# The one-hot matrices of the second edge-summing pass: made by ScalarE instead of VectorE

## The chip, the cores and the metric

The kernel runs on one core of a Trainium2 chip. The metric is the device time of one execution, in microseconds (us). TensorE multiplies, VectorE and ScalarE work elementwise, GpSimd here mostly issues indirect transfers (gathers), and SyncE issues plain transfers; the five run side by side and meet at semaphores. In the rows PE is TensorE, PEld its loading of weights, DVE VectorE, ACT ScalarE, POOL GpSimd and SP SyncE; a q behind the name is the engine's sequencer.

## The reference

Two layers of a graph network over 6250 nodes of 256 features and 100000 edges. The first layer is relational, and this case is about it:

```
h = max(layernorm(x), 0)
proj_f[r, n] = h[n] @ Wf[r]          # 16 relations; the same with Wb for the way back
m_forward[d]  = mean over edges into d   of (proj_f[type, src] + forward_bias)
m_backward[s] = mean over edges out of s of (proj_b[type, dst] + backward_bias)
x = x + 2 * h @ loop_weight + self_bias + m_forward + m_backward
```

The second layer is attention with 8 heads over the same edges: a softmax over the edges into each node, then the weighted sum of the sources' rows.

## The kernel before

Nodes stand in 49 blocks of 128, one node to a partition. A first stage (up to some 870 us) normalises x, multiplies each block with all 16 relations' forward weights and writes the products to a table in HBM, one row per pair of node and relation; meanwhile VectorE sorts the edges twice, by destination and by source, and pads them so that 832 tiles of 128 edges (T = 832) belong to one block each. Padding edges get the place 1000 (NOWHERE), which matches no node.

Then come two summing passes of 832 tiles each, the forward pass (890 to 2004 us) and the backward pass (to 3123 us). For each tile GpSimd issues one gather (line 542) that fetches the 128 table rows of its edges into one of 16 slots of `rows`. TensorE multiplies the tile's one-hot matrix (128 edges by 128 nodes, in one of 16 slots of `oh`) with those rows into one of four PSUM banks (line 875, two instructions per tile in the trace). VectorE adds the bank to the sum of the tile's block (line 1282). In the forward pass TensorE also makes the backward table between the tiles (line 866). In the first 49 of the 52 turns of the backward pass, 16 tiles each, VectorE also folds one block's forward mean into x by two instructions (`mean_of`, lines 1267 and 1268).

One-hots are made in halves of 8 tiles. `one_hots` (line 1253) is one VectorE instruction of 128x1024 elements that compares a row of 0 to 127 with each edge's place in its block. VectorE makes those of half n + 1 ahead of its adds of half n, into the other half of `oh`; its last add of half n - 1 tells that this half of `oh` is free. TensorE waits for them at the first tile of each half (line 872).

GpSimd copies eight row numbers at a time to `idxst` (line 534). Ahead of every fourth gather it waits until the tile 13 places back, counted from the first gather of the four, has been multiplied (line 540), so it runs at most 16 tiles ahead. `agg_done` counts multiplied tiles and starts at 16 (RING); `acc_free` counts adds and starts at 4.

ScalarE has nothing in the backward pass but one clearing of `acch` (line 692), which waits for the 49 folded means. In the attention stage later it makes one-hots in another way (lines 725 to 733): eight `Square` instructions with minus the place as bias, which give the squared distance, and one `Relu` over the half, max(0, 1 - 2 * square), which is 1 at distance zero and 0 elsewhere.

Of the kernel before, what the change touches and what calls it, by code (L numbers as in the profile page):

```python
# [10 lines left out]
ALU = mybir.AluOpType  # L11
ACT = mybir.ActivationFunctionType
# [83 lines left out]
def build(nc, x, src, dst, typ, wf, wb, wloop, bf, bb, bself, w1, att_src, att_dst, b1, out):  # L96
# [8 lines left out]
    T = -(-(E // P + NB) // 32) * 32  # L105
    assert T <= COLS
    HALF = 8
    TQ = T // 16
    IT2 = T // 16
    HALVES = T // HALF  # L110
# [19 lines left out]
    with ExitStack() as ctx:  # L130
        def sb(name, shape, dt):
            return ctx.enter_context(nc.sbuf_tensor(name, shape, dt))

        def sem(name):
            return ctx.enter_context(nc.semaphore(name))
# [22 lines left out]
        iota_row = sb("iota_row", [P, P], F16)  # L158
# [5 lines left out]
        ones32 = sb("ones32", [P, P], F32)  # L164
# [12 lines left out]
        oh, at = carve(at, [16, P], F32)  # L177
# [3 lines left out]
        for s in range(2):  # L181
            v, at = carve(at, [EW], F16)
# [5 lines left out]
        for i in range(2):  # L188
            v, _ = carve(at, [COLS], F32)
            keys.append(v)  # L190
            v, at = carve(at, [COLS], I32)
# [45 lines left out]
        sloc = [sb(f"sloc{s}", [P, T], F16) for s in range(2)]  # L237
# [13 lines left out]
        xh = sb("xh", [P, 2, D], F32)  # L251
        hT = sb("hT", [P, 2, 2, P], F32)
        wl = sb("wl", [P, 2, D], F32)
        bias_rows = sb("bias_rows", [P, 4, D], F32)
        adst = wl[:, :, :].rearrange("p c o -> p (c o)")[:, 0:NB * H]
        w1x = sb("w1x", [P, 2, DH + H], F32)
        att_rows = sb("att_rows", [P, 2, D], F32)
# [48 lines left out]
        ast_free = sem("ast_free")  # L306
        oh_ready = sem("oh_ready")
        agg_done = sem("agg_done")
        acc_free = sem("acc_free")
        gid_ready = sem("gid_ready")  # L310
        gid_T = sem("gid_T")
# [58 lines left out]
        RING = 16  # L370
# [238 lines left out]
        def _(act):  # L609
# [78 lines left out]
            act.wait_ge(rel_psum, 16 * NB)  # L688
            nc.scalar.memzero(accb).then_inc(accb_zero, 1)

            act.wait_ge(accf_folded, 1)
            nc.scalar.memzero(acch).then_inc(acch_zero, 1)  # L692

# [91 lines left out]
        def _(pe):  # L785
# [76 lines left out]
            def relations(it, g):  # L862
                n = 8 * (NB + it) + g
                pe.wait_ge(rel_copied, n - 1)
                for c in range(2):
                    mm = nc.tensor.matmul(bank[g % 2][:, :], hT[:, 0, c, :], wrel[:, 2 * g:2 * g + 2, c, :], start=(c == 0), stop=(c == 1))  # L866
                mm.then_inc(rel_psum, 1)

            def sum_tiles(k, it, nodes):
                for u in range(16):  # L870
                    if u % HALF == 0:
                        pe.wait_ge(oh_ready, 2 * (k * IT2 + it) + u // HALF + 1)
                    pe.wait_ge(gathered[u], 16 * (k * IT2 + it + 1))
                    pe.wait_ge(acc_free, 16 * (k * IT2 + it) + u + 1)
                    nc.tensor.matmul(bank[4 + u % 4][:, 0:DA], oh[:, u, :], rows[:, u, 0:DA], start=True, stop=True).then_inc(agg_done, 1)  # L875
                    if nodes and u == 1:
                        pe.wait_ge(hT_again, it + 2)
                    if nodes and u % 2:
                        relations(it, u // 2)
# [5 lines left out]
            with pe.Fori(0, NB) as it:  # L885
                sum_tiles(0, it, True)
            with pe.Fori(NB, IT2) as it:
                sum_tiles(0, it, False)
            with pe.Fori(0, IT2) as it:
                sum_tiles(1, it, False)  # L890
# [115 lines left out]
        def _(dve):  # L1006
            V = nc.vector
            link = Link(dve, dv)
# [242 lines left out]
            def one_hots(s, n, slot):  # L1251
                at = sloc[s][:, bass.ds(n * HALF, HALF)].unsqueeze(2).to_broadcast([P, HALF, P])
                V.tensor_tensor(slot, iota_row[:, :].unsqueeze(1).to_broadcast([P, HALF, P]), at, ALU.is_equal).then_inc(oh_ready, 1)  # L1253

            def blocks_of(s, t):
                return load_blocks(mybir.EngineType.DVE, s, t)
# [13 lines left out]
            def sum_tiles(s, total, it, last):  # L1270
                for h in range(2):
                    n = 2 * it + h
                    if not (last and h):
                        one_hots(s, n + 1, oh[:, (1 - h) * HALF:(2 - h) * HALF, :])
                    blks = blocks_of(s, n * HALF)
                    for u in range(HALF):
                        tg = s * T + n * HALF + u
                        a = total[:, bass.ds(blks[u] * DA, DA)]
                        dve.wait_ge(agg_done, RING + tg + 1)

                        dve.wait_ge(acc_free, 4 + tg)
                        V.tensor_tensor(a, a, bank[4 + u % 4][:, 0:DA], ALU.add).then_inc(acc_free, 1)  # L1282
# [3 lines left out]
            with dve.Fori(0, IT2 - 1) as it:  # L1286
                sum_tiles(0, accf, it, False)
            sum_tiles(0, accf, IT2 - 1, True)
            dve.wait_ge(acc_free, 4 + T)
            degrees(0, accf)  # L1290

            dve.wait_ge(accb_zero, 1)
            one_hots(1, 0, oh[:, 0:HALF, :])
            with dve.Fori(0, NB) as it:
                link.loop(it, 2)
                mean_of(0, accf, it)
                sum_tiles(1, accb, it, False)
# [226 lines left out]
```

## Time and profile before

| | us |
|---|---|
| time, median of 3 runs | 4661.19 (4658.56 to 4666.02) |
| the profiled execution: its time | 4661.45 |
| its span, first to last instruction | 4659.4 |
| first stage with the sort | to about 880 |
| forward pass, first gather to last add | 889.5 to 2004.2 |
| backward pass, first gather to last add | 1991.6 to 3123.1 |
| normalising, node rows, attention, output | 3123 to 4659 |

A row of a timeline reads: start, duration, engine, line, operation, output <- input, count, and in brackets the engine's idle time before it and what ended that. A row of groups reads: line, engine, operation, tiles, shapes, count, then busy time and the mean of one in ns, then idle time ahead and what ended it.

### The profile page before, as it was taken

How to read it: one execution, taken by the hardware profiler on the slowest of the kernel's cores; microseconds unless marked ns; L12 is line 12 of the kernel's file. 1: busy time of each engine (PE TensorE's matmuls, PEld its weight loads, DVE VectorE, ACT ScalarE, POOL GpSimd, SP SyncE). 2: the span in 40 equal slices, each digit the busy share in tenths (PEclk: the TensorE clock that was granted, in tenths of full speed). 3: DMA queues.
4: the chain of work that ended last, by engine and by line, in shares of the span. 5: the costliest groups of instructions: out<-in, count | busy, mean ns of one | idle time of the engine just before them, and what ended most of it. 6: DMA issues, size and time to landing. Idle time of an engine off the chain costs nothing.

```text
span 4659.4 us, 56522 instructions
## 1 busy us (share of the span) xinstructions
PE 3789.5 (81%) x11150; PEld 2130.1 (46%) x11151; DVE 2582.7 (55%) x5471; ACT 1283.8 (28%) x2543; POOL 2748.8 (59%) x2913
## 2 busy tenths in 40 slices
PE   6899899899999999878888888765677667667773
PEld 2444444455555555433333333324455445445452
DVE  7668675144444444444444444446566666666667
ACT  2553333222222222200000000003454544444442
POOL 1000000277777777777777777777766666666662
PEclk9999999999999999965555555658676776776766
DMA  6233233566666666643333333342433334344353
GB/s 193 107 145 139 108 130 145 186 203 205 204 205 204 205 204 205 169 102 97 97 97 98 98 97 98 98 70 95 123 114 106 112 110 110 108 112 112 105 111 85
DMA packets 244687, 618.61 MB, mean 133 GB/s; under 512 B 55093, under 2 KB 107465, under 8 KB 244546
## 3 DMA queue, kind: packets, MB, share of 16 engines
q0 software_dynamic: 119808, 330.72, 27.6%
q1 hardware_dynamic: 124738, 286.52, 17.1%
q14 instruction: 115, 0.94, 0.1%
q8 instruction: 26, 0.43, 0.0%
HBM read 388.98 MB, written 228.06 MB: 132 GB/s over the span
## 4 chain that ended last, share of the span: by engine, by line
PE 48%; POOL 16%; issue 15%; DVE 12%; DVEq 3%; DMA 3%; SPq 1%; ACT 1%; POOLq 0%; ACTq 0%
PE bank L866 15%; POOL arena L542 13%; PE bank L813 10%; PE bank L959 9%; PE bank L875 8%; PE bank L921 4%; DVE arena L1087 2%; DMA arena<-table,idxst 2%; DVE arena L1427 2%; DVE arena L1088 2%; DVEq L376 2%; POOL xin L555 1%; POOL xr L557 1%; PE bank L822 1%; DVE wreg L1367 1%
## 5 line engine op out<-in xcount | busy, mean ns | idle before, releaser
L542 POOL DMA_INDIRECT arena<-table,idxst x1664 | 1696.1, 1019 | 480.9 <-issue 402.3
L875 PE MATMUL bank<-arena 128*128 128x257 f32 x3328 | 1366.4, 527 | 240.0 <-DMA arena<-table,idxst 148.7
L875 PEld LDWEIGHTS bank<-arena 128*128 128x128 f32 x3328 | 716.3, 244 | 992.4 <-issue 472.4
L866 PE MATMUL bank<-wreg,hT 128*128 128x512 f32 x1568 | 742.3, 596 | 9.8 <-ACT hT L678 9.8
L813 PE MATMUL bank<-wreg,hT 128*128 128x512 f32 x1568 | 705.4, 603 | 19.3 <-ACT wreg L625 18.7
L1282 DVE TENSOR_TENSOR arena<-arena,bank 128x257 f32 x832 | 352.2, 423 | 642.8 <-PE bank L875 583.6
L1282 DVE TENSOR_TENSOR wreg<-wreg,bank 128x257 f32 x832 | 352.0, 423 | 570.7 <-PE bank L875 525.7
L530 POOL COPY idxst<-sidx 128x8 int32<-128x8 int32 x2 | 0.4, 194 | 874.2 <-DMA table<-wreg 874.2
L1427 DVE TENSOR_TENSOR arena<-arena,bank 128x264 f32 x832 | 355.8, 428 | 206.2 <-PE bank L959 114.5
L813 PEld LDWEIGHTS bank<-wreg,hT 128*128 128x128 f32 x1568 | 300.2, 194 | 359.1 <-issue 354.4
L684 ACT COPY wreg<-bank 128x512 f32<-128x512 f32 x392 | 229.6, 586 | 793.0 <-PE bank L866 793.0
L586 POOL DMA_INDIRECT arena<-gtab,idxst x288 | 297.3, 1032 | 181.9 <-PE bank L959 111.5
L866 PEld LDWEIGHTS bank<-wreg,hT 128*128 128x128 f32 x1568 | 294.4, 190 | 235.3 <-issue 187.9
L625 ACT COPY wreg<-bank 128x512 f32<-128x512 f32 x392 | 229.3, 585 | 468.1 <-PE bank L813 443.7
L586 POOL DMA_INDIRECT wreg<-gtab,idxst x272 | 282.5, 1039 | 124.2 <-issue 73.1
L586 POOL DMA_INDIRECT xr<-gtab,idxst x272 | 279.2, 1026 | 119.8 <-issue 72.2
L692 ACT ACTIVATE arena<-arena 128x12936 uint32<-128x12936 uint32 x1 | 11.0, 10983 | 1093.2 <-DVEq L1299 1093.2
L959 PE MATMUL bank<-arena 128*128 128x264 f32 x576 | 229.5, 550 | 63.1 <-DVE arena L1420 59.3
L921 PEld LDWEIGHTS bank<-wl,wreg 128*128 128x128 f32 x1664 | 232.1, 222 | 70.0 <-issue 67.8
L1253 DVE TENSOR_TENSOR arena<-iota_row,sloc 128x1024 f32<-128x1024 f16 x208 | 254.4, 1223 | 14.9 <-DVE xr L1268 7.9
L921 PE MATMUL bank<-wl,wreg 128*128 x1664 | 234.7, 277 | 31.2 <-issue 30.6
L729 ACT ACTIVATE arena<-iota_row,sidx 128x128 f32<-128x128 f16 x832 | 253.2, 386 | 3.3 <-PE bank L959 0.6
(194 smaller groups left out, 3515.6 us busy)
## 6 DMA issues: line engine op xcount, KB each, us to landing
table<-wreg SPq DMA_DIRECT2D x392, 512.0 KB, 2.9
arena<-table,idxst POOLq DMA_INDIRECT x1664, 2.9
wreg<-locd SPq DMA_DIRECT2D x52, 512.0 KB, 3.8
hTd<-hT SPq DMA_DIRECT2D x49, 128.0 KB, 2.6
xin<-hTd SPq DMA_DIRECT2D x49, 128.0 KB, 3.0
xr<-in_x SPq DMA_DIRECT2D x6, 896.0 KB, 11.1
wreg<-segd SPq DMA_DIRECT2D x52, 96.5 KB
arena<-gtab,idxst POOLq DMA_INDIRECT x288, 2.9
```

Of the source, the lines that this page charges most:

```text
L542: pool.indirect_dma_start(to(slot), None, from_table, bass.IndirectOffsetOnAxis(idxst[:, j, u:u + 1], 0)).then_inc(gathered[slot], 16)
L586: pool.indirect_dma_start(ring[r][:, u, :], None, gtab, bass.IndirectOffsetOnAxis(idxst[:, r, u:u + 1], 0)).then_inc(fetched[r][q], 16)
L684: nc.scalar.copy(stage[:, g // 2 % 2, (g % 2) * 2 * D:(g % 2 + 1) * 2 * D], bank[g % 2][:, :]).then_inc(rel_copied, 1)
L729: nc.scalar.activation(oh[:, u, :], iota_row[:, :], ACT.Square, bias=minus_loc[:, bass.ds(n * 16 + u, 1)]).then_inc(oh_squares, 1)
L813: mm = nc.tensor.matmul(bank[6 + g % 2][:, :], hT[:, b % 2, c, :], wrel[:, 2 * g:2 * g + 2, c, :], start=(c == 0), stop=(c == 1))
L866: mm = nc.tensor.matmul(bank[g % 2][:, :], hT[:, 0, c, :], wrel[:, 2 * g:2 * g + 2, c, :], start=(c == 0), stop=(c == 1))
L875: nc.tensor.matmul(bank[4 + u % 4][:, 0:DA], oh[:, u, :], rows[:, u, 0:DA], start=True, stop=True).then_inc(agg_done, 1)
L921: mm = nc.tensor.matmul(bank[3][:, u * H:(u + 1) * H], ohT[:, u * P:(u + 1) * P], adst[:, bass.ds(blks[u % 8] * H, H)], start=True, stop=True)
L959: nc.tensor.matmul(bank[4 + u % 4][:, 0:DH], oh[:, u, :], ring[r][:, u, :], start=True, stop=True).then_inc(summed, 1)
L1253: V.tensor_tensor(slot, iota_row[:, :].unsqueeze(1).to_broadcast([P, HALF, P]), at, ALU.is_equal).then_inc(oh_ready, 1)
L1282: V.tensor_tensor(a, a, bank[4 + u % 4][:, 0:DA], ALU.add).then_inc(acc_free, 1)
L1427: V.tensor_tensor(a, a, bank[4 + u % 4][:, 0:DH], ALU.add).then_inc(added, 1)
```

## The change

In the backward pass ScalarE makes the one-hots, by the squares and the `Relu` that it uses in the attention stage. VectorE writes minus the places once, ahead of the pass, into two buffers that are free then (`hT` and `xh`), and no longer issues `one_hots` in that pass. TensorE waits for a semaphore of ScalarE's. The clearing of `acch` on ScalarE now stands behind the last half's one-hots. The loop over the 104 halves is written out in ScalarE's program.

```diff
+        back_minus_loc = [v[:, :, :, :].rearrange("p a c n -> p (a c n)") if v is hT else v[:, :, :].rearrange("p a d -> p (a d)") for v in (hT, xh)]
...
+            def back_one_hots(g):
+                half = oh[:, (g % 2) * HALF:(g % 2 + 1) * HALF, :]
+                act.wait_ge(agg_done, RING + T + HALF * g - HALF)
+                for u in range(HALF):
+                    t = HALF * g + u
+                    nc.scalar.activation(half[:, u, :], iota_row[:, :], ACT.Square,
+                                         bias=back_minus_loc[t // 512][:, t % 512:t % 512 + 1]).then_inc(back_squares, 1)
+                act.wait_ge(back_squares, HALF * (g + 1))
+                nc.scalar.activation(half, half, ACT.Relu, bias=ones32[:, 0:1], scale=-2.0).then_inc(back_oh_ready, 1)
+
+            act.wait_ge(back_minus, 1)
+            for g in range(HALVES):
+                back_one_hots(g)
+
             act.wait_ge(accf_folded, 1)
             nc.scalar.memzero(acch).then_inc(acch_zero, 1)
...
-                        pe.wait_ge(oh_ready, 2 * (k * IT2 + it) + u // HALF + 1)
+                        pe.wait_ge(back_oh_ready if k else oh_ready, 2 * it + u // HALF + 1)
...
-                    if not (last and h):
+                    if s == 0 and not (last and h):
                         one_hots(s, n + 1, oh[:, (1 - h) * HALF:(2 - h) * HALF, :])
...
-            one_hots(1, 0, oh[:, 0:HALF, :])
+            link(V.tensor_scalar(back_minus_loc[0], sloc[1][:, 0:512], -1.0, None, ALU.mult), wait=False)
+            link(V.tensor_scalar(back_minus_loc[1][:, 0:T - 512], sloc[1][:, 512:T], -1.0, None, ALU.mult))
+            dve.sem_inc(back_minus, 1)
```

## Rows read from the trace of the kernel before

**Rows 1.** The page, part 1: busy time, share of the span, instructions.
```profile
PE 3789.5 (81%) x11150; PEld 2130.1 (46%) x11151; DVE 2582.7 (55%) x5471; ACT 1283.8 (28%) x2543; POOL 2748.8 (59%) x2913
```

**Rows 2.** Busy time by stretch: length, engines, granted TensorE clock, DMA share, GB/s.
```profile
880.00:1980.00 1100.00, 1058.85 (x3214) 607.13 (x3212) 468.39 (x922) 257.09 (x445) 852.30 (x928) 0.98 0.67 202
...
2012.70:3075.30 1062.60, 876.52 (x1594) 380.34 (x1592) 502.85 (x995) 10.98 (x1) 835.43 (x888) 0.57 0.34 98
```

**Rows 3.** The chain that ended last, 2200 to 2300 us, shares by line.
```profile
by line: POOL arena L542 58.2%; issue 33.7%; DMA arena<-table,idxst 5.7%; POOL idxst L534 1.9%; PE bank L875 1.4%; POOLq L534 0.4%; POOLq L531 0.3%; POOLq L535 0.3%; POOLq L540 0.3%; POOLq L536 0.2%
```

**Rows 4.** Groups of POOL, 2012.7 to 3075.3 us.
```profile
L542 POOL DMA_INDIRECT arena<-table,idxst x790 | 815.1, 1032 | 226.7 <-issue 201.8 <-POOL idxst L534 16.0 <-PE bank L875 8.8
L534 POOL COPY idxst<-sidx 128x8 int32 x98 | 20.4, 208 | 0.4
```

**Rows 5.** The instruction at line 542: ns, shortest, median, longest of both passes.
```profile
L542 POOL DMA_INDIRECT arena<-table,idxst x1664: 942/946/1969, 889.5 to 3108.0; - x185
```

**Rows 6.** Timeline of POOL, 2079.96 to 2092.67 us.
```profile
2079.96 1.19 POOL L542 DMA_INDIRECT arena<-table,idxst  x1 [0.30 <-issue]
2081.45 1.69 POOL L542 DMA_INDIRECT arena<-table,idxst  x1 [0.30 <-issue]
2083.45 0.95 POOL L542 DMA_INDIRECT arena<-table,idxst  x1 [0.30 <-issue]
...
2087.27 0.98 POOL L542 DMA_INDIRECT arena<-table,idxst  x1 [0.16 <-POOL idxst L534]
...
2091.05 1.62 POOL L542 DMA_INDIRECT arena<-table,idxst  x1 [0.30 <-issue]
```

**Rows 7.** Timeline of DVE, the same stretch.
```profile
2079.85 0.48 DVE L1267 SCALAR_TENSOR_TENSOR xr<-arena,inv,xr  x1 [0.21 <-issue]
2080.46 0.49 DVE L1268 SCALAR_TENSOR_TENSOR xr<-bias_rows,has,xr 128x256 f32 x1
2081.10 1.22 DVE L1253 TENSOR_TENSOR arena<-iota_row,sloc 128x1024 f32<-128x1024 f16 x1 [0.16 <-DVE xr L1268]
...
2090.63 1.22 DVE L1253 TENSOR_TENSOR arena<-iota_row,sloc 128x1024 f32<-128x1024 f16 x1
```

**Rows 8.** Timeline of the attention stage, 4007 to 4011 us: ScalarE's one-hots, gathers beside.
```profile
4007.18 2.45 ACT L729 ACTIVATE arena<-iota_row,sidx 128x128 f32<-128x128 f16 x8
...
4008.80 0.95 POOL L586 DMA_INDIRECT arena<-gtab,idxst  x1 [0.30 <-issue]
4009.75 1.15 ACT L733 ACTIVATE arena<-arena,ones 128x1024 f32<-128x1024 f32 x1
...
4010.05 0.95 POOL L586 DMA_INDIRECT arena<-gtab,idxst  x1 [0.30 <-issue]
```

**Rows 9.** Timeline where the backward pass starts.
```profile
2005.39 1.23 DVE L1253 TENSOR_TENSOR arena<-iota_row,sloc 128x1024 f32<-128x1024 f16 x1
2005.46 1.97 POOL L542 DMA_INDIRECT arena<-table,idxst  x1 [0.30 <-issue]
...
2006.84 8.36 PE L875 MATMUL bank<-arena 128*128 128x257 f32 x24 [3.15 <-DVE arena L1253]
...
2012.79 0.98 POOL L542 DMA_INDIRECT arena<-table,idxst  x1 [0.16 <-issue]
```

**Rows 10.** Timeline: VectorE's negation of 832 places, made later for the attention stage.
```profile
3125.07 0.63 DVE L1309 TENSOR_SCALAR sidx<-sloc 128x832 f32<-128x832 f16 x1 [0.15 <-DVE sidx L1307]
```

**Rows 11.** Timeline where the backward pass ends: last gather, last add.
```profile
3108.03 0.95 POOL L542 DMA_INDIRECT arena<-table,idxst  x1 [0.30 <-issue]
...
3122.65 0.42 DVE L1282 TENSOR_TENSOR wreg<-wreg,bank 128x257 f32 x1 [1.28 <-PE bank L875]
```

**Rows 12.** Timeline of ACT: the clearing that is moved.
```profile
3049.15 10.98 ACT L692 ACTIVATE arena<-arena 128x12936 uint32<-128x12936 uint32 x1 [1093.24 <-DVEq L1299]
```

**Rows 13.** Groups of PE, 2012.7 to 3075.3 us.
```profile
L875 PE MATMUL bank<-arena 128*128 128x257 f32 x1594 | 877.5, 662 | 186.1 <-DMA arena<-table,idxst 125.4 <-DVE wreg L1282 43.6 <-issue 0.8
```

**Rows 14.** Timeline of PE, one run of five tiles at the lower clock.
```profile
2419.27 6.13 PE L875 MATMUL bank<-arena 128*128 128x257 f32 x10 [0.66 <-DVE wreg L1282]
```

More of the change, by code:

```diff
@@ L308, in build @@
         agg_done = sem("agg_done")
+        back_minus = sem("back_minus")
+        back_squares = sem("back_squares")
+        back_oh_ready = sem("back_oh_ready")
         acc_free = sem("acc_free")
```

## The prediction

> **What bounds the kernel now.** I read the page's busy shares first, then busy time by stretch, then the chain of waits inside the stretch that the change touches, then that stretch's groups and timelines. Over the whole span no engine is full [rows 1], so a share says nothing here; the stage has to be found. By stretch, the backward pass shows PE busy 876.5 of 1062.6 us at a mean granted clock of 0.57, that is, mostly at the lower of its two levels (1.2 GHz), POOL 835.4, DVE 502.9 and ACT 11.0 [rows 2]. PE's 82% looks like the bound. The chain says otherwise: in 100 us of the pass 58.2% is POOL's gather instruction and 33.7% "issue", the 0.30 us that stands between two gathers, and PE has 1.4% [rows 3]. So the pass goes at the pace at which POOL issues gathers: 790 of them take 815.1 us, 226.7 us of gaps and 20.4 us of index copies, 1062 in all, which is the stretch [rows 4]. What shortens this pass is a shorter gather instruction, and nothing else.
>
> An unhindered gather takes 946 ns (median and nearly the shortest) [rows 5], but in the pass the mean is 1032 [rows 4]. Set POOL's timeline beside DVE's. The one-hot instruction of 2081.10 runs to 2082.32; the gather that starts inside it, at 2081.45, takes 1.69 and ends at 2083.14, 0.82 behind it. The one of 2090.63 runs to 2091.85; the gather of 2091.05 ends at 2092.67, again 0.82 behind it. The first of the two instructions of `mean_of` runs from 2079.85 to 2080.33; the gather of 2079.96 ends at 2081.15, 0.82 behind it [rows 6, 7]. A gather that starts inside a VectorE instruction with two operands in SBUF is held at its start until that ends, then needs its remaining 0.82 us. The adds, with one operand in PSUM, hold nothing: gathers beside them keep 0.95. So VectorE's one-hots cost no time as VectorE's work, of which it has plenty to spare; they cost time as a brake on POOL.
>
> **The change part by part.**
>
> *One-hots off VectorE (gain).* Were all 790 gathers unhindered, they would take 790 x 0.946 = 747.3, and 790 / 8 x 0.03 = 3.0 more because the first behind an index copy takes 0.98 [rows 5, 6]: 750.3. They take 815.1 [rows 4], so 64.8 us is holding. Some of it is `mean_of`'s and stays: 37 gathers of the pass take 1.08 to 1.20, of which the one of 2079.96 stands for all [rows 6], about 0.2 each, 7.4. The rest, 64.8 - 7.4 = 57.4 us, is the one-hots'. They are taken from the path that sets the end, one for one, as long as POOL stays the bound.
>
> *`mean_of` (stays, may shift).* 49 pairs of instructions of 0.48 and 0.49 [rows 7]. What they cost depends on where in them a gather starts, and the change moves the adds in front of them a little. If none is caught, 7.4 is gained; if each pair holds a gather for nearly one whole instruction, 0.45, it is 49 x 0.45 = 22, a loss of 15 against now. I take no difference: a gather's landing, its matmul and its add set when `mean_of` starts, and those keep their distances.
>
> *One-hots on ScalarE.* In the attention stage the eight squares and the `Relu` run from 4007.18 to 4010.90, 3.72 us, and the gathers beside them take 0.95: ScalarE holds nothing [rows 8]. Its squares of half g wait for the last tile of half g - 2, so they have all the time of half g - 1, and PE needs them after it. At the lower clock a half of PE takes 8 x 1.226 = 9.8 us (five tiles in 6.13) [rows 14]. The 3.72 are hidden with some 6 to spare; even at the clock of 2006.84, 24 instructions in 8.36, so 0.70 a tile [rows 9], a half takes 5.6. If that cover were gone, the pass would take up to 104 x 3.9 = 406 us more.
> The Trainium skill speaks against this part: ScalarE: Activation LUTs, section Rules for kernel authors, has relu, add and multiply go to VectorE, as ScalarE is slower per element. The trace agrees on the price, 3.72 against 1.22 us for the same half. By that rule alone, with the one-hots on the path, the sum would be 104 x 2.5 = 260 us worse; the chain of waits has neither of the two on it, so I don't add it.
>
> *The start (loss).* VectorE's first one-hots start at 2005.39, and PE starts at 2006.84. Instead come two negations, together about 0.8 (832 places in one instruction take 0.63 [rows 10]), 3.72 on ScalarE, and two crossings between engines of about 0.2: PE starts at about 2005.39 + 0.8 + 3.72 + 0.4 = 2010.3, 3.5 us later. The 17th gather, which starts at 2012.79 now, waits for the first four tiles. They'd be done at 2010.3 + 4 x 0.70 = 2013.1, or, at 1.226 each, at 2015.2 [rows 9, 14]. So POOL loses 0.3 to 2.4; I take 1.3. The negation may itself hold one gather, at most 0.6, hidden under this wait.
>
> *The end (no part of the gain).* The last gather is issued at 3108.03 and its add starts at 3122.65, 14.6 us later, far more than a gather's 0.95 and a tile's 1.23 [rows 11, 14]. The last 26 tiles are mostly padding, and there the landing of transfers is late, not POOL. The stretch summed above ends at 3075.3, ahead of them, so holding saved in them counts for nothing.
>
> *The clearing of `acch`* moves from 3049 to behind ScalarE's last one-hots. It takes 10.98 [rows 12]. Those one-hots are released some 16 tiles, over 20 us, ahead of the last add, so it ends ahead of the pass; its reader is VectorE in the attention stage, over 100 us on. Nothing. On ScalarE's queue nothing else stands behind the new waits until then; no DMA is moved.
>
> *PE, next in line.* At the lower clock throughout, 790 tiles need 790 x 1.226 = 968.5 us. The new pace of POOL is 1062.6 - 57.4 = 1005.2. So PE has 37 us to spare, 3.6%. It is close, but it is not the bound.
>
> Sum: -57.4 + 1.3 = -56.1 us. The profiled execution has 4661.45, 0.3 above the median, so nothing has to be converted: **4661.4 - 56.1 = 4605 us.** Bounds of the unknown terms: `mean_of` -7 to +15, the start -1 to +1: 4597 to 4621.
>
> **The rivals.**
>
> *PE takes over (smaller gain).* Today PE waits 43.6 us for banks and 125.4 for data in the stretch [rows 13]. If it stays at the lower clock and keeps the waits for banks and half of those for data, it needs 968.5 + 43.6 + 62.7 = 1075, and nothing is gained; with the waits for banks alone 1012, a gain of 50. Midway: 1043, gain 19, minus the start: 4643. For: PE is at 0.57 and has little to spare. Against: both kinds of waits come from VectorE's one-hots, which delay adds and gathers; and in the stretch where PE is busy 1058.9 of 1100 us, the granted clock is 0.98 (2.4 GHz) [rows 2], so a PE that falls behind gets the higher level. The Trainium skill says the same (TensorE: Matmul & The Clock Gate, Part 1: throttled by default, activity releases it); by that page this rival undoes itself. Chance 0.08.
>
> *Late one-hots (slower).* Place: PE's wait at the first tile of each half. Squares of half g wait for half g - 2, so two halves can't take less than one pass through the multiplication of a half, 9.8 at the lower clock, and one making of one-hots, A, measured 3.72. Today two halves of POOL take 2 x 1062.6 / 98.75 = 21.5. So the kernel is slower than before once A exceeds 21.5 - 9.8 = 11.7 us, three times the measured. At A = 13 a half takes 11.4 instead of 10.76: 104 x 0.64 = 67 us, 4728. For: a written-out program of some 1000 instructions on ScalarE, of which no row shows the supply here, and waits between squares and `Relu`. Against: 3.72 in the rows, waits included. Chance 0.04.
>
> *ScalarE holds gathers too (the change doesn't do what it says).* If it is the writing of 128x1024 elements that holds POOL and not VectorE's operands, the `Relu` of 1.15 does it as well, and the time stays within some 10 us of 4661; the start alone would give 4663. The gathers of 4008.80 and 4010.05 beside ScalarE's work, 0.95 each, speak against it [rows 8]. The Trainium skill (SBUF — State Buffer, section SBUF: two separate sides) has only VectorE and GpSimd share a port pair, as a lock, and ScalarE never in it; the trace agrees with 0.95. Chance 0.06.
>
> **How the numbers follow.** Forecast 0.82 (4597 to 4621), PE takes over 0.08, late one-hots 0.04, no effect 0.06. To hold 8 in 10 the range takes in the forecast's bounds and the nearer part of the PE rival, to a gain of 30: 4595 to 4631. A measurement of this kernel can tell about 0.2%, 9 us, from no change. Faster: 0.82 and 0.07 of the PE rival, 0.89; same: its remaining 0.01 and 0.04 of no effect, 0.05; slower: 0.04 and the 0.02 of no effect in which ScalarE holds more than VectorE did, 0.06.
>
> **What would show it.** Gathers of the backward pass with a mean of about 0.96 us and none near 1.7; starts of every eighth gather 10.1 to 10.3 us apart instead of 10.76; ScalarE's nine instructions once a half, ending over 5 us ahead of PE's first tile of their half; PE starting the pass near 2010; the same tail of 14 us behind the last gather; nothing else moved after the pass. Wrong, if PE or ScalarE heads the chain of this stretch, if gathers beside `Relu` are long, or if gathers caught by `mean_of` grow to 0.4 each.

## The result, and the profile after

The changed kernel takes 4631.83 us (median, 4623.65 to 4642.27), the kernel before 4661.19 (4653.71 to 4666.02): ratio 0.9942, 95% interval 0.9923 to 0.9961. It gained 29 us where 56 were forecast, and lies 0.8 us above the top of the range. The profiled execution after took 4631.83, its span is 4629.9, so the two spans differ by 29.5 us. Stage by stage, from the starts of gathers and the ends of adds, in the two profiled executions:

| stage | before | after | difference |
|---|---|---|---|
| up to the first gather of the backward pass | 1991.6 | 1989.1 | -2.5 |
| its first gather to its 17th | 21.2 | 24.2 | +3.0 |
| the next 790 gathers | 1062.6 | 1004.0 | -58.6 |
| from there to the last add of the pass | 47.7 | 47.2 | -0.5 |
| to the first gather of the attention stage | 129.3 | 128.5 | -0.8 |
| first to last gather of the attention stage | 1299.0 | 1330.0 | **+31.0** |
| to the end | 108.0 | 106.9 | -1.1 |

The pass gained what it was to gain. Half of that was given back 128 us later, in a stage of which the change touches no line.

The page after, busy time by engine (answers [rows 1]): VectorE has 116 us less, ScalarE 375 more.

```profile
PE 3823.0 (83%) x11150; PEld 2167.3 (47%) x11151; DVE 2466.8 (53%) x5369; ACT 1658.3 (36%) x3479; POOL 2715.6 (59%) x2913
```

Busy time by stretch after: the forward pass, the 790 gathers (both answer [rows 2]) and the attention stage. Columns: stretch, length, busy time of PE, PEld, DVE, ACT, POOL with instructions, granted TensorE clock, DMA share, GB/s.

```profile
880.00:1980.00 1100.00, 1057.07 (x3212) 606.36 (x3210) 467.06 (x921) 256.67 (x444) 853.19 (x931) 0.98 0.66 202
2013.30:3017.30 1004.00, 870.44 (x1597) 380.45 (x1595) 384.87 (x895) 359.26 (x900) 776.83 (x889) 0.57 0.36 103
3193.00:4523.00 1330.00, 944.05 (x3609) 690.36 (x3609) 848.63 (x1972) 619.53 (x1256) 904.39 (x883) 0.67 0.40 109
```

The attention stage before, in the same view:

```profile
3252.40:4551.40 1299.00, 901.02 (x3609) 653.60 (x3609) 846.93 (x1969) 617.58 (x1254) 873.68 (x882) 0.70 0.41 112
```

In the pass the clock is 0.57 as before and POOL's 790 gathers are shorter. In the attention stage PE has the same 3609 instructions, but they take 43 us longer at a lower granted clock, 0.67 against 0.70, while VectorE and ScalarE are as busy as they were.

The chain of waits after, 2200 to 2300 us, shares by line (answers [rows 3]): POOL's gathers still head it, neither PE nor ScalarE does.

```profile
by line: POOL arena L546 56.1%; issue 36.1%; DMA arena<-table,idxst 3.6%; POOL idxst L538 1.9%; PE bank L893 1.2%; POOLq L538 0.5%; POOLq L535 0.3%; POOLq L539 0.3%; POOLq L544 0.3%; POOLq L540 0.2%
```

POOL's groups after, 2013.3 to 3017.3 us (answers [rows 4]), and PE's group of the same stretch (answers [rows 13]):

```profile
L546 POOL DMA_INDIRECT arena<-table,idxst x791 | 758.1, 958 | 230.8 <-issue 199.6 <-POOL idxst L538 16.0 <-PE bank L893 15.2
```

```profile
L893 PE MATMUL bank<-arena 128*128 128x257 f32 x1597 | 871.1, 659 | 133.6 <-DMA arena<-table,idxst 92.0 <-DVE wreg L1300 22.6 <-issue 1.0
```

A gather takes 0.958 us in the mean instead of 1.032; none of these 790 takes over 1.25, where 82 took 1.4 or more before. PE's idle time for data and banks fell from 169 to 115 us, and none of it ends on ScalarE.

POOL and ScalarE in the stretch that answers [rows 6]; between two halves nothing holds a gather, not even beside the `Relu` (line 703) or the squares (line 700):

```profile
2085.79 0.95 POOL L546 DMA_INDIRECT arena<-table,idxst  x1 [0.30 <-PE bank L893]
2087.04 0.95 POOL L546 DMA_INDIRECT arena<-table,idxst  x1 [0.30 <-PE bank L893]
2088.30 0.95 POOL L546 DMA_INDIRECT arena<-table,idxst  x1 [0.30 <-issue]
2089.55 0.94 POOL L546 DMA_INDIRECT arena<-table,idxst  x1 [0.30 <-issue]
```

```profile
2079.49 1.15 ACT L703 ACTIVATE arena<-arena,ones 128x1024 f32<-128x1024 f32 x1
2086.78 2.44 ACT L700 ACTIVATE arena<-iota_row,hT 128x128 f32<-128x128 f16 x8 [6.14 <-PE bank L893]
2089.26 1.15 ACT L703 ACTIVATE arena<-arena,ones 128x1024 f32<-128x1024 f32 x1
```

The start of the pass after, all engines (answers [rows 9]): the negations, ScalarE's first half, PE's start, the 17th gather.

```profile
2004.13 0.43 DVE L1311 TENSOR_SCALAR hT<-sloc 128x512 f32<-128x512 f16 x1
2004.47 0.32 DVE L1312 TENSOR_SCALAR xh<-sloc 128x320 f32<-128x320 f16 x1
2004.89 2.44 ACT L700 ACTIVATE arena<-iota_row,hT 128x128 f32<-128x128 f16 x8 [50.36 <-DVEq L1313]
...
2007.36 1.15 ACT L703 ACTIVATE arena<-arena,ones 128x1024 f32<-128x1024 f32 x1
...
2008.75 7.38 PE L893 MATMUL bank<-arena 128*128 128x257 f32 x24 [6.35 <-ACT arena L703]
...
2013.26 0.97 POOL L546 DMA_INDIRECT arena<-table,idxst  x1 [3.92 <-PE bank L893]
```

PE stood idle 6.35 us ahead of its first tile instead of 3.15, and GpSimd 3.92 ahead of its 17th gather instead of 0.16.

**Where the 31 us went.** The attention stage is a loop of 16 turns with three batches each, and four batches behind it. A batch is measured here from one start of VectorE's `apply_factor` (line 1412 before, 1432 after) to the next. Whole batches, in the view by stretch: before, the first and the second batch of one turn; after, a first batch of each kind.

```profile
3526.67:3550.76 24.09, 17.34 (x74) 12.77 (x73) 17.09 (x40) 12.25 (x25) 14.87 (x16) 0.71 0.39 108
3550.76:3579.94 29.18, 24.14 (x74) 17.96 (x73) 17.11 (x40) 12.36 (x25) 18.38 (x19) 0.50 0.37 101
```

```profile
3391.70:3420.69 28.99, 24.13 (x74) 17.97 (x73) 17.09 (x41) 12.36 (x25) 16.56 (x17) 0.50 0.33 94
3627.87:3651.59 23.72, 17.33 (x74) 12.75 (x73) 17.10 (x40) 12.25 (x25) 15.35 (x15) 0.72 0.37 104
```

The same 74 PE instructions take 17.3 us where the granted clock averages 0.71, and 24.1 where it is 0.50 throughout, that is 1.2 GHz and never 2.4. The batch grows by 5 us. Of the 48 batches in the loop, 5 take 29 to 30 us before and 11 after: 6 x 5 = 30. The other differences nearly cancel: among the first two batches of the turns, 6 take 26 to 27 us after and 3 before (some 8 us more), but the quick first batches are 0.35 us shorter, and one of the four batches behind the loop takes 23.4 us instead of 28.6.

Which batch misses the higher level? The same place in successive turns shows it: from 11 to 14 us into the first batch of turns 2 to 4 before, then into the second batch of turn 4, then into the first of turn 5 (last column but two: granted clock).

```profile
3388.44:3391.44 3.00, 3.00 (x20) 2.33 (x19) 1.46 (x5) 0.43 (x1) 1.64 (x3) 0.84 0.31 80
3462.92:3465.92 3.00, 3.00 (x19) 2.38 (x17) 1.40 (x5) 0.43 (x1) 1.82 (x3) 0.74 0.37 95
3537.67:3540.67 3.00, 3.00 (x18) 2.40 (x16) 1.39 (x5) 0.43 (x1) 1.84 (x3) 0.68 0.34 94
3561.76:3564.76 3.00, 3.00 (x13) 2.43 (x13) 1.13 (x4) 0.43 (x1) 2.27 (x3) 0.50 0.38 96
3620.61:3623.61 3.00, 3.00 (x20) 2.42 (x19) 1.39 (x5) 0.43 (x1) 1.75 (x3) 0.85 0.35 90
```

PE is busy for all 3 us in each of them. Yet before, the clock rises a little later in the batch from turn to turn, so the mean falls from 0.84 over 0.74 to 0.68; then one batch gets no rise at all and takes 29 us, and with that the clock is back in place. The rise isn't tied to the batch: it drifts against it, and when it has drifted far enough a batch pays. After, in the first batches of turns 3 to 6, the miss comes in every second turn; in turn 6 the second batch missed.

```profile
3402.70:3405.70 3.00, 3.00 (x14) 2.44 (x12) 1.02 (x3) 0.43 (x1) 2.39 (x3) 0.50 0.38 100
3482.23:3485.23 3.00, 3.00 (x20) 2.40 (x19) 1.03 (x4) 0.43 (x1) 2.37 (x3) 0.81 0.37 99
3556.54:3559.54 3.00, 3.00 (x14) 2.47 (x13) 1.04 (x4) 0.43 (x1) 2.36 (x3) 0.50 0.38 101
3638.87:3641.87 3.00, 3.00 (x19) 2.43 (x19) 1.03 (x4) 0.43 (x1) 2.37 (x3) 0.75 0.39 101
```

What moved in the attention stage, when no line of it had changed? VectorE before, in the first batch of turn 4, and after, in the first batch of turn 6: the adds for tiles 2 to 4 of the batch (line 1427 before, 1447 after).

```profile
3531.83 1.23 DVE L1420 TENSOR_TENSOR arena<-arena 128x1024 f32<-128x1024 f32 x1
3532.97 0.42 DVE L1427 TENSOR_TENSOR arena<-arena,bank 128x264 f32 x1
3533.90 1.00 DVE L1427 TENSOR_TENSOR arena<-arena,bank 128x264 f32 x2 [0.50 <-DVE arena L1427]
```

```profile
3633.03 1.23 DVE L1440 TENSOR_TENSOR arena<-arena 128x1024 f32<-128x1024 f32 x1
3634.17 1.56 DVE L1447 TENSOR_TENSOR arena<-arena,bank 128x264 f32 x3
```

Before, VectorE stands still ahead of the second add, although nothing that the trace records holds it: start to start 0.93 us, where the three adds after take 1.56 together. It does so in every turn and at the same instruction, and a quick first batch takes 24.0 us with it and 23.7 without. By the expectation recorded for a_pad7, VectorE's program ahead of this loop is 7 instructions shorter in the changed kernel. So the theory to test: the change moved where this stall falls; each turn became shorter, 74.3 us instead of 74.8 when its first two batches are quick; and the shorter turn misses the higher clock more often.

### The profile page after: what moved, and what is told of

It reads as the page before. It is cut to its first block, busy times and chain, and to the rows that moved or that the text cites. A ratio compares the mean times of both kernels' runs of the same rounds, so it can differ in the third digit from the quotient of the medians.

```text
span 4629.9 us, 57256 instructions
## 1 busy us (share of the span) xinstructions
PE 3823.0 (83%) x11150; PEld 2167.3 (47%) x11151; DVE 2466.8 (53%) x5369; ACT 1658.3 (36%) x3479; POOL 2715.6 (59%) x2913
## 4 chain that ended last, share of the span: by engine, by line
PE 52%; issue 14%; POOL 13%; DVE 12%; DMA 3%; DVEq 3%; SPq 1%; ACT 1%; POOLq 0%; ACTq 0%
PE bank L884 15%; POOL arena L546 12%; PE bank L977 11%; PE bank L831 10%; PE bank L893 8%; PE bank L939 5%; DMA arena<-table,idxst 2%; DVE arena L1105 2%; DVE arena L1106 2%; DVEq L380 2%; DVE arena L1447 1%; PE bank L840 1%; POOL xin L559 1%; DVE wreg L1387 1%; PE bank L821 1%
## 5 line engine op out<-in xcount | busy, mean ns | idle before, releaser
L546 POOL DMA_INDIRECT arena<-table,idxst x1664 | 1635.1, 983 | 485.1 <-issue 401.3
L590 POOL DMA_INDIRECT arena<-gtab,idxst x288 | 314.7, 1093 | 180.3 <-PE bank L977 107.3
L700 ACT ACTIVATE arena<-iota_row,hT 128x128 f32<-128x128 f16 x512 | 156.4, 388 | 443.5 <-PE bank L893 393.1
L977 PE MATMUL bank<-arena 128*128 128x264 f32 x576 | 251.9, 596 | 62.1 <-DVE arena L1440 58.7
L939 PEld LDWEIGHTS bank<-wl,wreg 128*128 128x128 f32 x1664 | 255.7, 241 | 72.3 <-issue 68.8
L939 PE MATMUL bank<-wl,wreg 128*128 x1664 | 256.4, 291 | 35.2 <-issue 34.9
L977 PE MATMUL bank<-wreg,arena 128*128 128x264 f32 x544 | 212.7, 542 | 24.6 <-DVE wreg L1440 24.6
```

Source lines behind the costliest of these rows:

```text
L546: pool.indirect_dma_start(to(slot), None, from_table, bass.IndirectOffsetOnAxis(idxst[:, j, u:u + 1], 0)).then_inc(gathered[slot], 16)
L590: pool.indirect_dma_start(ring[r][:, u, :], None, gtab, bass.IndirectOffsetOnAxis(idxst[:, r, u:u + 1], 0)).then_inc(fetched[r][q], 16)
L939: mm = nc.tensor.matmul(bank[3][:, u * H:(u + 1) * H], ohT[:, u * P:(u + 1) * P], adst[:, bass.ds(blks[u % 8] * H, H)], start=True, stop=True)
L977: nc.tensor.matmul(bank[4 + u % 4][:, 0:DH], oh[:, u, :], ring[r][:, u, :], start=True, stop=True).then_inc(summed, 1)
```

## The experiments

Each kernel's stages from its own profiled execution; the times are medians. Stage: attention, first to last gather. Slow: batches of 29 us or more among the loop's 48. Turn: mean of those of turns 1 to 15 whose first two batches are quick and whose third isn't slow; the last turn is left out, as its third batch is some 3 us shorter in most kernels. Stage, slow and turn are of one execution each, and executions of one kernel differ: the twelve of b_wait04 reach from 4640.4 us (mean granted clock 0.797) to 4664.8 us (0.779).

| kernel | time | ratio to before (95%) | last add of the pass | stage | slow | turn |
|---|---|---|---|---|---|---|
| before | 4661 to 4670 | 1 | 3123.1 | 1299.0 | 5 | 74.8 |
| after | 4631.8 | 0.9942 (0.9923 to 0.9961) | 3064.5 | 1330.0 | 11 | 74.3 |
| a_pad7 | 4605.8 | 0.9876 (0.9847 to 0.9905) | 3065.1 | 1302.9 | 7 | 74.8 |
| b_pad7 | 4682.3 | 1.0050 (1.0033 to 1.0066) | 3120.9 | 1317.1 | 8 | 74.5 |
| a_rolled | 4628.3 | 0.9934 (0.9909 to 0.9959) | 3059.5 | 1324.6 | 11 | 74.4 |
| b_psum | 4607.0 | 0.9876 (0.9839 to 0.9914) | 3058.9 | 1316.7 | 8 | 75.3 |
| b_psum_act | 4609.1 | 0.9871 (0.9854 to 0.9888) | 3067.1 | 1299.5 | 4 | 74.8 |
| a_wait02 | 4614.6 | 0.9880 (0.9864 to 0.9895) | 3064.8 | 1312.3 | 6 | 74.7 |
| a_wait04 | 4598.8 | 0.9848 (0.9828 to 0.9868) | 3066.8 | 1287.0 | 2 | 75.3 |
| a_wait09 | 4598.6 | 0.9854 (0.9831 to 0.9877) | 3066.5 | 1292.6 | 0 | 75.5 |
| b_wait04 | 4653.1 | 0.9975 (0.9962 to 0.9988) | 3122.6 | 1288.6 | 3 | 75.1 |
| b_psum_act_wait04 | 4599.6 | 0.9850 (0.9828 to 0.9872) | 3057.8 | 1299.2 | 4 | 75.2 |

**a_pad7 and b_pad7: seven instructions that do nothing.** VectorE counts up a semaphore of its own seven times more, behind the negation that it makes for the attention stage; a_pad7 adds this to the changed kernel, b_pad7 to the one before.

```diff
             dve.sem_inc(minus_ready, 1)
+            for _ in range(7):
+                dve.sem_inc(pace, 1)
```

> The changed kernel with seven semaphore increments on VectorE between the backward pass and the attention stage, so that the attention loop stands at the same place in VectorE's program as in the kernel before. Placement theory (the 0.37 us stall of VectorE that stands ahead of one add of the loop's first batch in the kernel before, and not in the changed one, comes from the place of the instruction in the program, and it decides how batches fall against TensorE's clock): the first gather to the last of the attention stage take 1299 us instead of 1330, undisturbed first batches 24.0 instead of 23.7, total 4603. ScalarE theory (its longer program slows the attention stage) and chance theory (the stage varies by itself): 1330 and 4632.

> The kernel before with the same seven increments: the loop moves by seven places and nothing of the change is made. Placement theory: the stall falls beside the 1.22 us message multiplication and is hidden, undisturbed first batches take 23.7, the attention stage about 1330, total about 4690, that is, 29 us slower by seven instructions worth 0.3 us. ScalarE theory and chance theory: 1299, total 4661.

The first came out at 4605.8 us, 26 less than the changed kernel, for seven instructions more. The second is 18 us slower than before. Both moved the stage and left the pass alone. (In b_pad7's trace the seven stand 0.09 us apart, some 0.65 us in all and not the 0.3 of the expectation, which the 18 us dwarf.) One line of the add's source view in each tells where the stall went: VectorE's idle time that ended on the add before it, us and times. In order: before, after, a_pad7, b_pad7.

```profile
  DVE arena L1427: 15.9, 52
```

```profile
  DVE arena L1447: 6.1, 27
```

```profile
  DVE arena L1449: 15.0, 48
```

```profile
  DVE arena L1429: 6.4, 27
```

Where the stall falls goes by the length of VectorE's program, not by the change's new work: with seven instructions 18 us of the stage came in one kernel and 27 went in the other. The sizes weren't exact: b_pad7's stage grew by 18 and not by the change's 31. It has 8 slow batches where after has 11: the stall alone doesn't say how many there are.

**a_rolled: ScalarE's program short again.** The rival was that ScalarE's written-out program (936 instructions more in the page) delays the stage. Its halves run here in two loops instead; VectorE's program is that of after.

```diff
-            for g in range(HALVES):
-                back_one_hots(g)
+            for part, (g0, g1) in enumerate(((0, 64), (64, HALVES))):
+                with act.Fori(0, (g1 - g0) // 2) as it:
+                    for h in range(2):
+                        back_one_hots(part, 2 * it + h, g0, h)
```

> The changed kernel with ScalarE's one-hots of the backward pass in two hardware loops instead of written out, ScalarE's program 845 instructions shorter, VectorE's unchanged. Placement theory: as the changed kernel, attention stage 1330, total 4632. ScalarE theory: attention stage back to 1299, total 4603. The backward pass is the same by both.

4628.3 us, a stage of 1324.6 and 11 slow batches: as in after. The length of ScalarE's program isn't the cause.

**b_psum: the same one-hots on VectorE, with one operand out of PSUM.** This asks whether it was VectorE's work or its two operands in SBUF that held the gathers. VectorE copies the row of numbers into an idle PSUM bank once and compares against it there; the rest is the kernel before.

```diff
-                V.tensor_tensor(slot, iota_row[:, :].unsqueeze(1).to_broadcast([P, HALF, P]), at, ALU.is_equal).then_inc(oh_ready, 1)
+                numbers = bank[2][:, 0:P] if s else iota_row[:, :]
+                V.tensor_tensor(slot, numbers.unsqueeze(1).to_broadcast([P, HALF, P]), at, ALU.is_equal).then_inc(oh_ready, 1)
...
+            link(V.tensor_copy(bank[2][:, 0:P], iota_row[:, :]))
```

> The kernel before, but in the backward pass VectorE's one-hot instruction reads the row of numbers from PSUM instead of SBUF: the same instruction on the same engine, one operand in SBUF instead of two; ScalarE does nothing. Operand theory (a VectorE instruction with two operands in SBUF holds a gather that starts inside it): gathers of the backward pass 0.96 us in the mean instead of 1.03, the pass 58 us shorter, total 4603 as VectorE's program moves by one place only. Rival (any VectorE work of 1.2 us that writes a half of one-hots holds them): 1.03 and 4661.

POOL's group of its pass:

```profile
L542 POOL DMA_INDIRECT arena<-table,idxst x789 | 757.1, 960 | 226.4 <-issue 197.7 <-POOL idxst L534 15.8 <-PE bank L875 12.8
```

One one-hot instruction of VectorE and the gather that starts inside it; in [rows 6, 7] the gather of 2081.45 stands at the same place and takes 1.69:

```profile
2092.94 1.23 DVE L1254 TENSOR_TENSOR arena<-bank,sloc 128x1024 f32<-128x1024 f32 x1 [0.16 <-DVE xr L1269]
```

```profile
2093.29 0.94 POOL L542 DMA_INDIRECT arena<-table,idxst  x1 [0.30 <-issue]
```

0.960 us a gather, as with ScalarE's one-hots, with VectorE doing all the work that it did before: its one-hots take 1.22 us as they did, 104 gathers of the pass start inside one, and each of them takes 0.94 to 0.95. So it was the second SBUF operand. The Trainium skill (SBUF — State Buffer, SBUF: two separate sides) has a VectorE operation with two SBUF inputs take the port pair that it shares with GpSimd, but only against a GpSimd operation that reads SBUF; the 1.032 and 0.960 agree, with gathers that take their row numbers from `idxst`. The pass also starts better than in after, 20.2 us from the first to the 17th gather instead of 24.2, with no work of ScalarE between VectorE's first instruction and PE. Its stage was again another one, 1316.7: with one VectorE instruction more the stall stands ahead of other adds, in the second and third batch.

**b_psum_act: the same, with the copy made by ScalarE.** VectorE's program then has the length that it has before.

```diff
+            nc.scalar.copy(bank[2][:, 0:P], iota_row[:, :]).then_inc(accb_zero, 1)
             nc.scalar.memzero(accb).then_inc(accb_zero, 1)
...
-            dve.wait_ge(accb_zero, 1)
+            dve.wait_ge(accb_zero, 2)
```

> The kernel before with one thing other: VectorE's one-hots of the backward pass read the row of numbers from a PSUM bank, and ScalarE, not VectorE, copies the row there, so that VectorE's program keeps the length it has in before. Theory (two costs: gathers held by a VectorE instruction with two SBUF operands, and the stall's place in VectorE's program): the pass gains what it gained in b_psum, its last add at about 3060 instead of 3123.1, and the attention stage, from its first gather to its last, is that of before, 1299 to 1303 us, because the stall lies ahead of the loop's first batch again; total 4598 to 4606. Rival (the stage's length follows from when it is reached, not from where VectorE's program stands): the stage is 1315 to 1330 as in b_psum, b_pad7 and after, total 4615 to 4635.

The stage is 1299.5, as in before, although it is reached 57 us sooner; that it is 1299.0 to half a microsecond is luck. The stage of a profiled execution goes with where VectorE's program stands, not with when it is reached. The time, 4609.1, is 3 us above the expected bounds: in the profiled execution the last add came at 3067.1, not near 3060, as the pass began 6 us later than in b_psum (1992.8 against 1986.7), and the stretch behind the last gather took 112.2 us instead of 108. It is no better than b_psum's 4607.0, for all that b_psum's profiled stage was 17 longer: b_psum's executions lie between 4591 and 4621, so one profiled stage tells a kernel's time to some 15 us only, and by the times alone this run decides nothing.

**a_wait02 and a_wait04: wasted time in each turn.** If the stage depends on how the turn's length stands to the rhythm of the clock, then a longer turn can make a shorter stage. To a_pad7, VectorE's clearing of 220 or 440 columns that nobody reads is added in the third batch of each turn; the rows of the trace give 242 and 425 ns for one.

```diff
+                if r == 2 and not last and not isinstance(n, int):
+                    V.memset(xh[:, :, :].rearrange("p a d -> p (a d)")[:, 0:220], 0.0)
                 add(n, 5, blks[5])
```

> a_pad7 with one instruction more in the third batch of each pass of the attention loop: VectorE clears 220 columns of a tile that nobody reads there, ahead of its add for tile 5, an estimated 0.24 us in each of 16 passes. Theory (the slow batches come where the stretch of full clock slips past the batch's work, a little further with each pass): a longer pass slips less, there are fewer batches of about 29 us, and the stage is shorter than a_pad7's 1303 us by 5 to 20; total 4585 to 4600, less than a_pad7's 4605.8, although work was added. Rival (added work is only added): the stage is up to 4 us longer, total 4606 to 4610.

> The same with 440 columns, an estimated 0.43 us in each of 16 passes. Theory: the pass's length is then about that at which the stretch of full clock stays in place, so hardly a batch of 29 us is left, stage 1275 to 1290, total 4575 to 4592. Rival (added work is only added): the stage is up to 7 us longer, total 4606 to 4613.

a_wait02 missed both expectations: 4614.6 us, a stage 9 us longer than a_pad7's for 16 x 0.24 = 4 us of work. Its turns didn't get longer, 74.7 against 74.8, and by the ratios it is level with a_pad7 (0.9880 and 0.9876). a_wait04's stage is shorter than a_pad7's, 1287.0 and within the theory's bounds; its time, 4598.8, is above the bounds of 4575 to 4592, and the intervals of its ratio and a_pad7's overlap. The clean comparison is between the two: they differ in the number of cleared columns alone, so no instruction has another place, and a_wait04's executions (4585.0 to 4608.2) all lie below a_wait02's (4611.1 to 4616.6). Granted clock of a_wait04 from 11 to 14 us into the first batch of turns 10 to 15:

```profile
3937.95:3940.95 3.00, 3.00 (x13) 2.42 (x11) 1.38 (x5) 0.43 (x1) 1.86 (x3) 0.50 0.38 104
4015.84:4018.84 3.00, 3.00 (x20) 2.42 (x19) 1.40 (x5) 0.43 (x1) 1.84 (x3) 0.80 0.37 98
4091.16:4094.16 3.00, 3.00 (x20) 2.40 (x19) 1.38 (x5) 0.43 (x1) 1.75 (x3) 0.84 0.36 102
4166.31:4169.31 3.00, 3.00 (x20) 2.40 (x19) 1.39 (x5) 0.43 (x1) 1.75 (x3) 0.85 0.33 94
4241.47:4244.47 3.00, 3.00 (x20) 2.42 (x19) 1.37 (x5) 0.43 (x1) 1.74 (x3) 0.86 0.33 84
4316.55:4319.55 3.00, 3.00 (x20) 2.41 (x19) 1.37 (x5) 0.43 (x1) 1.75 (x3) 0.85 0.33 86
```

From turn 12 to 15 the rise hardly moves, 0.84 to 0.86, where before the mean fell from 0.84 to 0.68 within two turns and then a batch missed. It doesn't hold for good: in turn 10 the clock is 0.50 at this place, and the first batches of turns 6, 10 and 16 take 26.8 us, 3 more than a quick one. Only 2 batches are slow, both in turn 7. a_wait02, with turns of 74.7, had six slow batches and six more of 26 to 28 us among the first two of a turn. Nor does the length alone tell: b_psum's turns take 75.3 as well, and it has 8 slow batches. A rise that stays in place for some turns spares batches; how many slow ones a length gives follows no rule that these runs show.

**a_wait09, b_wait04: the length without the stall, and without the change.** a_wait09 is the changed kernel itself, whose first batches have no stall, with two clearings of 480 columns (458 ns each); b_wait04 is the kernel before with the clearing of 440.

```diff
+                if r == 2 and not last and not isinstance(n, int):
+                    V.memset(xh[:, :, :].rearrange("p a d -> p (a d)")[:, 0:480], 0.0)
+                    V.memset(hT[:, :, :, :].rearrange("p a c n -> p (a c n)")[:, 0:480], 0.0)
                 add(n, 5, blks[5])
```

> The changed kernel itself (VectorE's program 7 instructions shorter, so no stall in the loop's first batch, which takes 23.7 us) with two clearings of 480 columns in the loop's third batch, an estimated 0.46 us each by the 425 ns of 440 columns and the 242 ns of 220. A pass of the loop whose first two batches are quick then takes an estimated 74.33 + 0.92 = 75.25 us, what it took in a_wait04. Theory (the length of a pass decides how often the full clock is missed, by whatever the length is made): attention stage 1285 to 1300 us, total 4590 to 4605. Rival (the stall ahead of the first batch itself is what counts): the stage stays at 1320 to 1345, total 4625 to 4650.

> The kernel before with the clearing of 440 columns in the loop's third batch and nothing else. Theory: the same 13 to 18 us off the attention stage as in a_wait04 (1299 to about 1284), the backward pass as in before: total 4645 to 4655 against about 4664. Rival (the shorter stage of a_wait04 came from when the changed pass reaches it): stage 1299 to 1306, total 4661 to 4672.

The attention stage of a_wait09, and that of b_wait04, by stretch:

```profile
3194.30:4486.90 1292.60, 878.50 (x3609) 626.60 (x3609) 860.85 (x2001) 617.56 (x1255) 897.04 (x882) 0.72 0.41 112
```

```profile
3251.90:4540.50 1288.60, 872.10 (x3609) 625.94 (x3609) 853.23 (x1988) 618.32 (x1256) 872.22 (x882) 0.73 0.41 112
```

Both times are within the theory's bounds, a_wait09's stage too; b_wait04's stage is 10 us shorter than before's, for 13 to 18 expected. VectorE does 12 us more in a_wait09 than in after (860.85 against 848.63) and the stage is 37 us shorter, at a granted clock of 0.72 instead of 0.67; no batch takes 29 us, though seven take 26.4 to 26.6 among the first two of a turn. So the stall isn't needed for a shorter stage: time added elsewhere in the turn does it too, 33 us in a_wait09 against after (4592.0 to 4602.0 against 4623.7 to 4642.3). And a part of the gain is to be had without the change, 11 us in b_wait04.

**b_psum_act_wait04: both together.** The edits of b_psum_act and b_wait04 in one kernel.

> b_psum_act with the clearing of 440 columns in the loop's third batch: the two gains together. Theory (they lie in different stages and add up): backward pass as in b_psum_act, last add at about 3066, attention stage 1282 to 1292, total 4590 to 4601. Rival: the stage stays at 1299, total 4609.

4599.6 us (4583.7 to 4601.9) is within the bounds, and by the times the two gains add up: 0.9871 x 0.9975 = 0.9846, measured 0.9850. But the profiled execution, 4595.3 us, doesn't show it the expected way: its stage is 1299.2, as the rival said, with turns of 75.2 and still four slow batches, one in the first turn, the others in turns 11 and 16; it was quick because its pass ended 9 us sooner than b_psum_act's (3057.8 against 3067.1). Whether the gain lies in the attention stage in the other executions isn't shown. The kernel is level with a_wait04 and a_wait09. These three have the lowest medians here, 1.5% below the kernel before and, by the ratios (0.985 to 0.994), 0.9% below the changed one; by the intervals a_pad7 and b_psum can't be told from them.

## Why the prediction was wrong

**The step that failed** is the last one of "what would show it": "nothing else moved after the pass". The sum converted a gain in the backward pass one for one into time, which takes the 1536 us behind it as fixed. They weren't: the attention stage grew by 31.0 us. None of the rivals contained this; the one that gave 4643 had a smaller gain for another reason. What moved them was no work of the change but the shorter program of VectorE: a_pad7, with seven instructions more that do nothing, has the attention stage near its old length (1302.9) and takes 4605.8 us, where 4605 was forecast. That shows the rest of the sum by itself, to within the spread of its executions (4594 to 4612); that the two agree to a microsecond is luck.

**One-hots off VectorE: right.** Holding was to shrink by 57.4 us. The stretch of the 790 gathers is 58.6 us shorter, and at the means of the two groups (1032 and 958 ns) the gathers themselves took 58 less. b_psum shows the reason as well, the two operands.

**`mean_of`: right.** 32 gathers still take 1.1 to 1.25 us, where 37 were counted (in the trace of before that is the number from 1.10 to 1.20; from 1.08, as the prediction has it, there are 39); the 791 of the group stand 9.8 us above 0.946 each, of which 3.0 are those behind an index copy and 6.8 `mean_of`'s, for 7.4.

**ScalarE's one-hots: right.** Eight squares and the `Relu` take 3.6 us a half (2086.78 to 2090.41) and behind the start none of PE's idle time ends on them. What the Trainium skill (ScalarE: Activation LUTs, Rules for kernel authors) says against ScalarE on price had no part in it, as taken.

**The start: mis-sized.** PE's start came 3.2 us later (6.35 against 3.15 of idle time), for a forecast of 3.5. But the 17th gather came 3.0 later by the first gather, for 1.3; 1.2 of that is the forward pass's own end (12.7 us from that first gather to its last add before, 13.9 after), so 1.8 is the change's, within the bounds of 0.3 to 2.4 and above the value taken.

**The end and the clearing: right.** Last gather at 3048.8, its add at 3064.06, 15.3 us for 14.6. The clearing runs from 3040.79 to 3051.76, ahead of the last add, and nobody waits.

**PE takes over, late one-hots, ScalarE holds gathers: none of the three.** POOL leads the chain, PE's waits shrank, and gathers beside the `Relu` take 0.95.

What could have been seen before: the attention stage had five batches of 29 us among quick ones of 24, in the trace of before. A stage whose time comes from how often it misses the higher clock is no constant. Its spread belonged into the range: the kernels without added clearings have 4 to 11 slow batches, which at 5 us each are 35 us from end to end. Which way the stage would move couldn't be read from that trace.

## What to carry to other kernels

A loop whose turns come out at two different lengths with the same instructions has a time that a change elsewhere can move: look for it ahead of a forecast, and put its spread into the range. Compare stage by stage before explaining a total, for a right mechanism and an unrelated loss can look like half a mechanism. Where a VectorE instruction holds GpSimd's gathers, one operand from PSUM may do what a move to another engine does.

## What was not expected of the hardware

**The clock and the loop's length.** The granted clock rises at a place in the batch that drifts over turns of 74.8 us (0.84, 0.74, 0.68, then a miss) and hardly moves over four turns of a_wait04, whose turns take 75.3 (0.84 to 0.86), though there too batches missed it ahead of those turns and behind them. The Trainium skill (TensorE: Matmul & The Clock Gate, Part 1) says that the interval on which the gate decides is free-running and doesn't reset when a kernel starts; a loop nearly in step with such a rhythm would drift like this. The rows agree with it, but the gate's own reading isn't in them.

**A stall at a fixed place of VectorE's program.** It lasts some 0.36 us: the two adds start 0.93 us apart, where those of after start 0.57 apart (three in 1.56, the last of them 0.43). It comes in every turn at the same instruction, moves when instructions are added ahead of the loop, and is back at the same add when the program is as long as before. In b_psum, one instruction of work longer than before, two such stalls lie 128 instructions apart in VectorE's trace, at the same add of the second and the third batch. What the engine waits for there no row shows, and it wasn't tried to settle it.
